# Counting gathered rows as arrived by half ring groups in a six-layer graph network

**Profiler page.** The page is one execution under the profiler, slowest core; times in us unless marked ns, Lnnn a source line. Parts: engine busy times, 40 slices in busy tenths (PEclk is TensorE's granted clock), DMA queues, the critical chain, the costliest instruction groups (busy, mean ns, idle before and its releaser), DMA issues. The chain is left out here.

```text
span 8898.1 us, 121425 instructions
## 1 busy us (share of the span) xinstructions
PE 5705.9 (64%) x21657; PEld 4218.3 (47%) x21682; DVE 4604.9 (52%) x9301; ACT 2126.7 (24%) x5639; POOL 5355.6 (60%) x5953
## 2 busy tenths in 40 slices
PE   6666657856664555565565656555656599966655
PEld 4444446645453444454444544444444444444444
DVE  7656655666666455545555455554333333334444
ACT  2555544433333000010000100002000044433332
POOL 0577760057775777757777677775777600047776
PEclk9988879978877788888888888888777799987777
DMA  2222237653333333333333333332333344433333
GB/s 60 89 106 105 106 129 230 214 156 105 105 105 115 110 105 105 105 102 105 105 105 105 107 112 111 111 107 86 105 105 105 110 135 136 135 117 105 105 105 116
DMA packets 569600, 1019.55 MB, mean 115 GB/s; under 512 B 106357, under 2 KB 393772, under 8 KB 569508
## 3 DMA queue, kind: packets, MB, share of 16 engines
q0 software_dynamic: 263648, 723.34, 27.4%
q1 hardware_dynamic: 294676, 288.31, 10.0%
q10 hardware_dynamic: 11184, 6.83, 0.3%
HBM read 757.50 MB, written 260.58 MB: 114 GB/s over the span
## 5 line engine op out<-in xcount | busy, mean ns | idle before, releaser
L1562 PE MATMUL ps_sum<-ring,onehot 128*128 x11936 | 3751.0, 483 | 2562.6 <-SPq L452 1441.2
L1562 PEld LDWEIGHTS ps_sum<-ring,onehot 128*128 128x128 f32 x11936 | 2892.9, 249 | 3366.4 <-issue 2812.8
L891 POOL DMA_INDIRECT ring<-table,stage x3920 | 3711.2, 947 | 1254.7 <-issue 1158.6
L1264 DVE TENSOR_TENSOR acc<-acc,ps_sum 128x256 f32 x4208 | 1768.5, 420 | 2635.6 <-PE ps_sum L1562 2157.6
L863 POOL DMA_INDIRECT by_src<-ring,stage x784 | 760.9, 971 | 349.9 <-issue 237.5
L891 POOL DMA_INDIRECT ring<-rel_table,stage x784 | 741.3, 946 | 279.5 <-issue 274.0
L682 ACT COPY stage<-D_idx 128x8 int32 (+1 forms) x294 | 57.2, 197 | 2838.9 <-PE ps_sum L1562 2834.4
L1462 PE MATMUL ps_sum<-ring,nhT 128*128 128x512 f32 x1568 | 711.8, 597 | 0.6
L1509 PE MATMUL ps_sum<-acc,keep 128*128 x1664 | 510.0, 461 | 286.5 <-DVE keep L1177 285.6
L908 POOL COPY acc<-zeros 128x256 f32 (+1 forms) x245 | 99.7, 407 | 973.2 <-ACT nodes L785 707.3
L1167 DVE TENSOR_TENSOR onehot<-ps_M,D_key 128x1024 f32<-128x1024 f32 x520 | 632.5, 1217 | 6.6 <-issue 5.7
(11 more groups left out here) (193 smaller groups left out, 3574.5 us busy)
## 6 DMA issues: line engine op xcount, KB each, us to landing
ring<-by_src SPq DMA_DIRECT2D x98, 1056.0 KB, 5.3
rel_table<-onehot SPq DMA_DIRECT2D x392, 256.0 KB, 2.1
ring<-table,stage POOLq DMA_INDIRECT x3920
table<-keep SPq DMA_DIRECT2D x147, 128.0 KB, 1.7
by_src<-ring,stage POOLq DMA_INDIRECT x784, 2.4
ring<-rel_table,stage POOLq DMA_INDIRECT x784
acc<-in_x_dram SPq DMA_DIRECT2D x12, 896.0 KB
hD<-nodes SPq DMA_DIRECT2D x49, 128.0 KB, 1.7
```

What stands on the lines that cost most here:

```text
L891: nc.gpsimd.indirect_dma_start(out=ring[:, slot, 0:D], out_offset=None, in_=table, in_offset=bass.IndirectOffsetOnAxis(ap=stage[:, slot:sl ...
L1264: nc.vector.tensor_tensor(a, a, ps_sum[:, of:of + 1, :], ALU.add).then_inc(added, 1)
L1562: ins = nc.tensor.matmul(ps_sum[:, of:of + 1, :], onehot[:, GROUP * (k % 2) + j, :], ring[:, ds(slot, 1), 0:D], start=not (pairs and j % 2 ...
```

**Old kernel.**

| | before |
|---|---|
| median of 3 runs | 8900.38 us (8897.94 to 8901.46) |
| the profiled execution's own time | 8899.81 us |
| its span | 8898.1 us |
| busy: PE (matmul), DVE (VectorE) | 5705.9 us (64%), 4604.9 us (52%) |
| busy: POOL (GpSimd), ACT (ScalarE) | 5355.6 us (60%), 2126.7 us (24%) |
| mean granted TensorE clock | 0.829 of full speed |

**Reference program.**

```python
h = relu(layernorm(x)); s = h @ W0
h1 = segment_sum(w[:, None] * s[dst], src)          # sums over the edges of a source node
h2 = segment_sum(w[:, None] * h1[dst], src)
x += relu(p0 * h1 + p1 * h2 + h)
h = relu(layernorm(x))
for l in range(3):                                   # mean of the neighbours
    agg = segment_sum(h[src], dst) * inv_deg
    h = h @ W_self[l] + agg @ W_neigh[l] + b[l]      # relu after the first two
x += h
h = relu(layernorm(x))
a = segment_sum(dinv[row] * dinv[col] * h[col], row) # row = src, col = dst
x += leaky(a @ W + b)
h = relu(layernorm(x))
msg = (h @ R[rel])[src] * w1 * sigmoid((h @ g[rel])[src])
x += relu(segment_sum(msg, dst))
```

**Modification.** Each ring group has two semaphores for its gathers instead of one, one for each half of 4 slots. `arrived` is raised twice per ring group, once per half: by SyncE's relay in layers 2 to 5, and by ScalarE after the scaling of each half in layers 1 and 6. The table that tells which ring group a step needs is now in units of half groups (the chunk's number shifted by 2 instead of 3). TensorE reads two such numbers per step group, one for each half of it, and waits for the half that the four steps need. The semaphores of earlier phases that are compared with the same table (`slots_ready`, `fields_out`) count twice per event.

```diff
-        gathered = [sem(f"rows_gathered{k}") for k in range(LAP)]
+        gathered = [[sem(f"rows_gathered{k}{h}") for h in range(2)] for k in range(LAP)]
@@ SyncE, relay(l)
-                        sp.wait_ge(gathered[k], 16 * GROUP * ((l - 1) * groups_of[k] + i + 1))
-                        sp.sem_inc(arrived, 1)
+                        for h in range(2):
+                            sp.wait_ge(gathered[k][h], 16 * HALF * ((l - 1) * groups_of[k] + i + 1))
+                            sp.sem_inc(arrived, 1)
@@ SyncE, sorted_rows
-                        sp.wait_ge(fields_out, 2 * (LAP * (i - 1) + k + 1))
+                        sp.wait_ge(fields_out, 4 * (LAP * (i - 1) + k + 1))
@@ ScalarE, scale(i, k)
-                    act.wait_ge(gathered[k], 16 * GROUP * ((l - 1) * groups_of[k] + i + 1))
-                    for j in range(GROUP * k, GROUP * (k + 1)):
-                        ins = nc.scalar.activation(ring[:, j, 0:D], ring[:, j, 0:D], ACT.Copy,
-                                                   scale=weight[:, ds(GROUP * LAP * i + j, 1)])
-                    ins.then_inc(arrived, 1)
+                    for h in range(2):
+                        act.wait_ge(gathered[k][h], 16 * HALF * ((l - 1) * groups_of[k] + i + 1))
+                        for j in range(GROUP * k + HALF * h, GROUP * k + HALF * (h + 1)):
+                            ins = nc.scalar.activation(ring[:, j, 0:D], ring[:, j, 0:D], ACT.Copy,
+                                                       scale=weight[:, ds(GROUP * LAP * i + j, 1)])
+                        ins.then_inc(arrived, 1)
@@ ScalarE, clear_slots: slots_ready by 2 instead of 1; GpSimd, copy_fields: fields_out by 2 instead of 1
@@ GpSimd, gathers
-                            ).then_inc(gathered[k], 16)
+                            ).then_inc(gathered[k][j // HALF], 16)
@@ VectorE, find_steps
-                step(nc.vector.tensor_scalar(step_int, step_chunk[k], 3, None, ALU.logical_shift_right))
-                step(nc.vector.tensor_scalar(step_need, step_int, 1.0, float(CHUNK_GROUPS), ALU.add, ALU.min))
+                step(nc.vector.tensor_scalar(step_int, step_chunk[k], 2, None, ALU.logical_shift_right))
+                step(nc.vector.tensor_scalar(step_need, step_int, 1.0, float(2 * CHUNK_GROUPS), ALU.add, ALU.min))
@@ TensorE, sums(l), pair
-                        need = pe.value_load(need_row[n][:, ds(GROUP * g + GROUP - 1, 1)], min_val=1,
-                                             max_val=CHUNK_GROUPS)
                         if l == 0:
+                            need = pe.value_load(need_row[n][:, ds(GROUP * g + GROUP - 1, 1)], min_val=1,
+                                                 max_val=2 * CHUNK_GROUPS)
                             pe.wait_ge(fields_out, 2 * need)
                         else:
-                            pe.wait_ge(arrived, (l - 1) * CHUNK_GROUPS + need)
+                            needs = [pe.value_load(need_row[n][:, ds(GROUP * g + HALF * (h + 1) - 1, 1)], min_val=1,
+                                                   max_val=2 * CHUNK_GROUPS) for h in range(2)]
                         for h in range(2):
                             pe.wait_ge(hots, groups_before(l) + g + 1)
...
+                            if l > 0:
+                                pe.wait_ge(arrived, (l - 1) * 2 * CHUNK_GROUPS + needs[h])
```

More of the change, by code:

```diff
@@ L700, in clear_slots @@
                 nc.scalar.copy(ring[:, GROUP * k:GROUP * (k + 1), D:D + FIELDS],
-                               record[:, ds(GROUP * (LAP * i + k), GROUP), :]).then_inc(slots_ready, 1)
+                               record[:, ds(GROUP * (LAP * i + k), GROUP), :]).then_inc(slots_ready, 2)
             def finish_rows(i, k):
@@ L737, in src_keys @@
             def src_keys(g):
-                need = act.value_load(need_row[1][:, ds(GROUP * g + GROUP - 1, 1)], min_val=1, max_val=CHUNK_GROUPS)
+                need = act.value_load(need_row[1][:, ds(GROUP * g + GROUP - 1, 1)], min_val=1, max_val=2 * CHUNK_GROUPS)
                 act.wait_ge(fields_out, 2 * need)
@@ L875, in copy_fields @@
                         nc.gpsimd.tensor_copy(to[:, ds(GROUP * (LAP * i + k), GROUP)],
-                                              ring[:, GROUP * k:GROUP * (k + 1), D + f]).then_inc(fields_out, 1)
+                                              ring[:, GROUP * k:GROUP * (k + 1), D + f]).then_inc(fields_out, 2)
             pool.wait_ge(psem("rows_added"), 1)
@@ L1181, in expand @@
                 dve.load(slots_r, slot_row[0][:, ds(GROUP * g, GROUP)])
-                need = dve.value_load(need_row[0][:, ds(GROUP * g + GROUP - 1, 1)], min_val=1, max_val=CHUNK_GROUPS)
+                need = dve.value_load(need_row[0][:, ds(GROUP * g + GROUP - 1, 1)], min_val=1, max_val=2 * CHUNK_GROUPS)
                 slots = [dve.snap(slot, min_val=0, max_val=LAP * GROUP - 1) for slot in slots_r]
```

**Forecast.** GpSimd's gathers, 1.25 us each and about 980 us per layer, were taken to pace the six layers; savings at the layer ends, 4.6 + 3 x (0.6 to 2.2) + 2 + (3.5 to 5.3), taken as 15 us, gave 8885 us, range 8873 to 8896.

**Effect.** The edit hardly moved the run time (-0.26%).

The changed kernel takes 8874.47 us (median of 9 runs, 8872.63 to 8878.02) beside 8898.9 us (9 runs, 8892.55 to 8901.46) for the kernel before: a ratio of 0.9974 with a 95% interval of 0.9964 to 0.9984, 24 us or 0.26% faster. The forecast was 8885 us, from 8873 to 8896.

The account below looks back on a forecast made before the run.

Parts of the forecast that it names:

- four steps instead of eight wait for a layer's last gather: End of each layer: only four of the last eight steps wait for the last row; 12 to 18 us together.
- The body gains nothing from earlier sums: Body of each layer: GpSimd paces it at 1.25 us per gather, so sums that start earlier only wait longer.
- The terms of the tails: Savings from last gather to last add, layer by layer: 12 to 18 us in sum, taken as 15 us.
- Layer 1: End of layer 1: second half's products added 3.0 us after the first, scaling about 1.65 us shorter; together about 4.6 us.
- layers 2 to 4: Ends of these layers: four adds end 2.2 us sooner, or only about 0.6 us if the PE's clock is lower.
- layer 5: End of layer 5, which has no scaling: estimated 2 us saved.
- layer 6: End of layer 6: scaling 1.65 us shorter, four adds fewer and earlier adds moved forward give 3.5 to 5.3 us.
- all of the last eight steps waited for the last row: Layer ends before the change: the last eight steps use just the last ring group, so all wait for its last row.
- The lower clock takes part of it back: Layer 2's end, 3 and 4 alike: a PE pausing between halves may run slower, four products taking about 1.7 us longer.
- The strongest way to a slower end: Short product bursts keep the PE's clock low and sums fall behind the gathers: some 20 us lost, about 8920 us; slower 0.05.
- that the sum ends with the tails: Outside the layer ends no gain was counted: nothing added on GpSimd, extra waits and second register load in idle time.
- the less likely case: Whole kernel faster by over 0.2%: chance 0.32, against 0.63 for within 0.2%.

Follow-up runs that it names:

- a second pair: The kernel before and the changed kernel, neither edited, run once more on another chip: 8918.33 us before and 8892.28 us after.

**Why the prediction was right in the tails and short in the sum.**

**The main cause: four steps instead of eight wait for a layer's last gather.** Cut by timelines, the six tails from the last gather's issue to the last add shrank from 79.0 to 64.5 us, 14.5 of the 23.6 us between the two profiled spans. With halves counted only in the last ring group of each layer the kernel kept the whole gain (8871.7 us, ratio to the kernel before 0.9974, interval 0.9964 to 0.9984, the same as with halves everywhere); with halves everywhere but there nothing clear of zero was left (8892.9 us beside 8894.9 us, ratio 0.9997, interval 0.9988 to 1.0006) and the tails were 81.2 us. With the edit in place but both halves of a ring group counted together they were 80.3 us. In these two kernels with long tails all eight last steps stand behind the last arrival in every layer; with halves in the last group four do.

**The body gains nothing from earlier sums: right.** The prediction said that GpSimd paces the layers with a gather every 1.25 us and that earlier sums only wait longer. The gather group kept 0.95 us of work and 0.30 us of gap. GpSimd's waits for freed slots, in the view of the waits (total, times, longest), before the change:

```profile
POOL ring L891 <- issue: 1432.6, 4555, 40.9
POOL ring L891 <- ACT stage L682: 44.2, 145, 0.3
```

The 145 waits put down to the slots are no longer than the ordinary gap of 0.3 us, so there was nothing to win. With halves everywhere but in each layer's last group the gather stretches took 5876.7 us, as long as with halves everywhere (5875.4 us) within 1.3 us.

**The terms of the tails: their sum was right, 12 to 18 us forecast and 14.5 us measured; the terms themselves only in part.** Layer 1 was put at 4.6 us and gave 4.7 us; layers 2 to 4 at 0.6 to 2.2 us each and gave 1.6, 2.4 and 0.8 us; layer 5 at 2 us and gave 1.4 us; layer 6 at 3.5 to 5.3 us and gave 3.4 us. The misses, in layers 3, 5 and 6, are at most 0.6 us and partly cancel, which is luck.

The prediction also said that all of the last eight steps waited for the last row in the kernel before. That held in layers 1, 2 and 5. In layers 3, 4 and 6 TensorE was behind and was released by VectorE's adds of the step group before, as in layer 4 of the kernel before:

```profile
5999.10 0.94 POOL L891 DMA_INDIRECT ring<-table,stage  x1 [0.30 <-issue]
...
6001.42 3.23 DVE L1264 TENSOR_TENSOR acc<-acc,ps_sum 128x256 f32 x6
...
6003.78 1.99 PE L1562 MATMUL ps_sum<-ring,onehot 128*128 x8 [1.32 <-DVE acc L1264]
6004.80 0.99 DVE L1264 TENSOR_TENSOR acc<-acc,ps_sum 128x256 f32 x2 [0.15 <-DVE acc L1264]
...
6006.05 1.99 PE L1562 MATMUL ps_sum<-ring,onehot 128*128 x8 [0.28 <-DVE acc L1264]
6006.23 4.36 DVE L1264 TENSOR_TENSOR acc<-acc,ps_sum 128x256 f32 x8 [0.44 <-DVE acc L1264]
```

In the changed kernel these earlier adds are done 2.2 to 4.4 us after the last issue, and there the last four steps do wait for the row. In layer 2 the 1.6 us are three parts: four adds fewer gave 2.2 us and the lower clock cost 1.8 us, as forecast, but TensorE also began its last products 4.8 instead of 5.9 us after the last issue, 1.2 us that no term had. Why it began later before isn't shown.

**The lower clock takes part of it back: right.** The PE now waits 3.0 to 4.9 us between the last two halves, and the last products run for all or most of their time at a granted clock of 0.50 (1.2 GHz): eight records in 3.77 us in layer 2, where sixteen took 3.71 us at 1.00 (2.4 GHz). The first add came 4.00 instead of 2.23 us after their start. The Trainium skill, "TensorE: Matmul & The Clock Gate", section "HAM oscillation — how this bites in real kernels", describes a kernel whose waits for data send the PE back to the lower clock before each burst; the trace agrees, with 0.50 after a wait of 4.87 us. With halves in the last group alone the PE came from other work in layers 2, 3, 4 and 6 and loaded eight weights in 1.59 us in layer 2; the tails were 60.0 us, 4.5 us shorter than with halves everywhere, 3.9 us of it in layers 2 to 4. The ratio of the whole time was the same, 0.9974.

**The strongest way to a slower end did not come.** It was that short bursts keep the PE slow and the sums fall behind. Over the gather stretch of layer 6 the granted clock went up, from 0.74 to 0.79, and in layer 2 it went from 0.81 to 0.80; the sums kept up with the gathers.

**The step that failed: that the sum ends with the tails.** Everything outside them was put at nothing. In the two profiled executions it was 9.1 us shorter (1.0 us ahead of layer 1, 5.3 us of gather stretches, 2.8 us of node stages), and in a second pair, on another chip than the variants, 13.4 us, where two executions of the kernel before lay 4.7 us apart. So 15 us were forecast and 24 us measured, across the 0.2% that had been thought the less likely case. That the time still fell inside the range, 1.5 us from its lower end, is owed to the range's width and not to a term of the sum.

Counting rows as arrived by halves is not needed for this remainder: with the rest of the edit but both halves of a ring group counted together the gather stretches (5873.4 us) and node stages (1075.5 us) were as short as with halves. That kernel took 8888.0 us beside 8894.9 us, a ratio of 0.9992 with an interval of 0.9983 to 1.0001, so by the time alone the remainder is not clear of zero. If each variant's median is taken together with its profiled tails, the time outside the tails is 8 us shorter than before in this variant and 4 us in the two with halves in the last group alone and everywhere but there; this is an estimate, as it sets medians beside one profile each. In all three TensorE still waits for each half of a step group by itself, and no run took this wait, the second register load or the second semaphore out. Which part of the edit shortens the rest is not shown.

What becomes shorter in the gather stretches can be named: 5.3 us in three parts. One is a pause of GpSimd behind the first gather of layer 2. Before:

```profile
2909.64 0.97 POOL L891 DMA_INDIRECT ring<-table,stage  x1 [1.93 <-issue]
2912.27 0.94 POOL L891 DMA_INDIRECT ring<-table,stage  x1 [1.66 <-issue]
```

and after:

```profile
2903.17 0.97 POOL L893 DMA_INDIRECT ring<-table,stage  x1 [1.94 <-issue]
2904.45 0.95 POOL L893 DMA_INDIRECT ring<-table,stage  x1 [0.30 <-issue]
```

The interval is 2.63 us in both traces of the kernel before and 1.28 us in all five of the changed kernel and its variants: 1.4 us, whose cause stays open. The second part is gathers that take longer: 31 in layers 2 to 4 before (over 1.005 us), 15 after, and 16 with both halves counted together. In layer 4 of the kernel before:

```profile
5256.06 0.29 DVE L1129 COPY nodes<-keep 128x256 f32 x1 [0.24 <-issue]
5256.11 1.06 POOL L891 DMA_INDIRECT ring<-table,stage  x1 [0.30 <-issue]
...
5257.35 0.42 DVE L1143 TENSOR_TENSOR keep<-keep,nodes  x1 [0.33 <-DVE keep L1150]
5257.48 1.12 POOL L891 DMA_INDIRECT ring<-table,stage  x1 [0.30 <-issue]
```

All 31 start within one of these two operations of VectorE, 19 within the copy and 12 within the addition, and all 31 end 0.81 to 0.82 us after that operation's end: they are held until it is over. Gathers that start within a one-hot comparison, which reads PSUM, stay at 0.95 us, and so do those that start before the copy or the addition does. The Trainium skill, "SBUF — State Buffer", section "Who interferes with whom", says that VectorE's copies in a two-port mode contend with GpSimd for a shared port pair, which the first to issue holds, and that VectorE's operations with two inputs in SBUF contend with GpSimd instructions that read SBUF. The trace agrees, with 1.06 and 1.12 us instead of 0.95 us. Without the first of a layer, the gather intervals of 1.3 us and more add up to 3.9 us above the ordinary ones before and 1.8 us after: 2.1 us. The third part is the ordinary interval, 1.2503 us before and 1.2499 us after: 1.8 us.

The held gathers go with the edit rather than with the execution: the two traces of the kernel before have 31 and 38 of them, the five of the changed kernel and its variants 11 to 21. That the sums now start at other times against the gathers, so that fewer gathers meet these operations, is a likely reason and not shown. Why the node stages take up to 1.6 us less each, and the time ahead of layer 1 some 1 to 3 us less, stays open.

**What to carry to other kernels.**

Where one engine paces a stage at a fixed rate, finer counting of what has arrived pays at the stage's end: multiply what is left behind the last arrival by the number of stages. Counting finely in the last group alone gave the same time here as counting finely everywhere. Check first what the last piece waits for: in three of the six layers it was not the last row. Look at the clock with which the last piece will run: a PE that has caught up and waits for it can get the lower clock and lose most of what fewer steps save (1.8 of 2.2 us in layer 2). And a sum of a dozen microseconds in nine thousand is little more than the 9 us by which pieces that no term named moved here, so such a forecast needs its own allowance for them.

**What was unexpected of the hardware.**

A gather that GpSimd issued while VectorE was inside a copy or an addition between SBUF tiles could be held until the operation's end. In layers 2 to 4 of the kernel before 46 gathers started within the copy, of which 19 took 1.01 to 1.07 us instead of 0.95 us, and 25 within the addition, of which 12 took 1.08 to 1.13 us; of the 129 during which one of these operations started none was lengthened. The ordinary gather period was 1.2494 to 1.2502 us in three traces on one chip and 1.2533 and 1.2535 us in two on another; the difference of at least 0.0031 us is some 15 us in this kernel.
